# Decoding 4-bit weights with byte-wide masks, in chunks of 1024 and 512 columns

### Which function is being tuned?

```python
# x: [512, 4, 512] f32; lut: [16]; gate_idx, up_idx: [1376, 512] int32; down_idx: [512, 1376] int32
def _ghost_linear(x, idx, lut):
    w = lut[idx]
    return jnp.einsum('bsh,oh->bso', x, w)
gate = _ghost_linear(x, gate_idx, lut)
up = _ghost_linear(x, up_idx, lut)
h = jax.nn.silu(gate) * up
return _ghost_linear(h, down_idx, lut)
```

### What was edited?

Gate and up of a tile become one chunk of 1024 columns; down stays one of 512. The indices are multiplied once by a constant that puts a shifted copy of the 4-bit index into each of the four bytes of the word, and one AND leaves in each byte one bit of the index. Both work in place. The masks of the copies, and the input of the leaves, are then bytes of that word, read as uint8 at a stride of four. Bit 0 comes out as 0 or 2, so the table's differences are halved once. The comparison on GpSimd is gone. The order of the work changes too: gate and up of tiles 0 and 1 are decoded ahead of the tiles, and while TensorE works on tile f the engines decode down of tile f and then gate and up of tile f + 2. The high part and the low part of gate and up are one instruction each, and the high part is made after the last silu of a tile. The waits, buffers and index loads follow that order.

```diff
-        idx_sb = sb("idx_sb", [P, 3, H], i32)
-        bit0 = sb("bit0", [P, 2, H], i32)
-        bits = sb("bits", [P, 3, H], i32)
-        leaf = sb("leaf", [P, 4, H])
-        w32 = sb("w32", [P, 3, H])
-        wgu = sb("wgu", [P, 2, 2, 2, H], f32r)
+        idx_sb = sb("idx_sb", [P, 2, 2 * H], i32)
+        leaf = sb("leaf", [P, 4, 2 * H])
+        w_gu = sb("w_gu", [P, 2, H])
+        wgu0 = sb("wgu0", [P, 2, 2, H], f32r)
+        w_down = sb("w_down", [P, H])
+        wgu1 = sb("wgu1", [P, 2, 2, H], f32r)
         hT = sb("hT", [P, FT, S * L])
         silu = sb("silu", [P, 2, 512])
+        wgu = (wgu0, wgu1)
+        w_ring = (w_gu[:, 0, :], w_gu[:, 1, :], w_down[:])
...
+        SHIFTS = (1, 7, 14, 21)
+        SPREAD = sum(1 << k for k in SHIFTS)
+        BYTE_BITS = sum(1 << (shift + k) for k, shift in enumerate(SHIFTS))
+        LAST = FT - 1
+        FIRST, SECOND = ("gate_up", 0), ("gate_up", 1)
...
+        def buffer(role, kind, parity):
+            if role:
+                return leaf[:, ROLES[parity][role], 0:wide(kind)]
+            return w_gu[:].rearrange("p w n -> p (w n)") if kind == "gate_up" else w_down[:]
+
+        def bit_of(k, kind, parity):
+
+            return idx_sb[:, parity, 0:wide(kind)].bitcast(u8).rearrange("p (n four) -> p n four", four=4)[:, :, k]
...
+                with sp.Fori(0, LAST - 2) as f:
+                    chunk_done("down", f)
+                    load_idx("down", f + 1)
                     store_wd(f)
-                store_wd(FT - 1)
+                    chunk_done("gate_up", f + 2)
+                    load_idx("gate_up", f + 3)
...
-                def leaves(f, c, par, js=range(7), first=False):
-
-                    n7 = f * 21 + 7 * c
-                    parity = (par + c) % 2
-                    act.wait_ge(bits_ready, f * 9 + 3 * c + 1)
+                def leaves(kind, f, js=range(7)):
+
+                    q, parity = nth_chunk(kind, f), side(kind, f)
+                    first = isinstance(f, int) and f == 0
+                    act.wait_ge(bits_ready, q + 1)
                     for j in js:
                         if j == 0:
-                            if not first:
-                                if c < 2:
-                                    act.wait_ge(wlo_ready, f * 2 + c - 1)
-                                else:
-                                    act.wait_ge(wd_stored, f * 16)
+                            if not first and kind == "gate_up":
+                                act.wait_ge(wlo_ready, f)
+                            elif not first:
+                                act.wait_ge(wd_stored, f * 16)
                         elif j in LEAF_AFTER:
-                            act.wait_ge(mux_ready, n7 + LEAF_AFTER[j])
-                        elif not (first and c == 0):
-                            act.wait_ge(mux_ready, n7 - 7 + LEAF_AFTER_LAST[j])
-                        A(buffer(LEAF_ROLE[j], c, parity), bit0[:, parity, :], ACT.Identity,
+                            act.wait_ge(mux_ready, q * 7 + LEAF_AFTER[j])
+                        elif not (kind == "gate_up" and first):
+                            act.wait_ge(mux_ready, q * 7 - 7 + LEAF_AFTER_LAST[j])
+                        A(buffer(LEAF_ROLE[j], kind, parity), bit_of(0, kind, parity), ACT.Identity,
                           bias=table[:, 2 * j:2 * j + 1], scale=table_gap[:, j:j + 1]).then_inc(leaf_ready, 1)
-                        if j == 3 and c:
-                            act.wait_ge(mux_ready, n7)
-                            if not first and not isinstance(f, int) or isinstance(f, int) and f >= 2:
-                                act.wait_ge(gate_up_out, f * 4 - 4)
-                            A(wgu[:, par, c - 1, 0, :], w32[:, c - 1, :], ACT.Copy).then_inc(whi_ready, 1)
+
+                def high_part(f, par):
+                    act.wait_ge(mux_ready, nth_chunk("gate_up", f) * 7 + 7)
+                    if not isinstance(f, int) or f >= 2:
+                        act.wait_ge(gate_up_out, f * 4 - 4)
+                    A(wgu[par][:, :, 0, :], w_gu[:], ACT.Copy).then_inc(whi_ready, 1)
...
                 def tile(f, par):
 
-                    for c in range(3):
-                        leaves(f + 1, c, par)
-                        silus(f, c)
+                    leaves("down", f)
+                    silus(f, 0)
+                    leaves("gate_up", f + 2, early)
+                    silus(f, 1)
+                    leaves("gate_up", f + 2, late)
+                    silus(f, 2)
                     silus(f, 3)
-
-                with act.Fori(1, FT - 2, 2) as f:
-                    tile(f, 0)
-                    tile(f + 1, 1)
-                tile(FT - 2, 0)
-                for tb in range(TB):
-                    silus(FT - 1, tb)
+                    high_part(f + 2, par)
+
+                tile(0, 0)
+                with act.Fori(1, LAST - 2, 2) as f:
+                    tile(f, 1)
+                    tile(f + 1, 0)
+                for f in (LAST - 1, LAST):
+                    leaves("down", f)
+                    for tb in range(TB):
+                        silus(f, tb)
...
-                def take_bit(k, f, c, parity):
-
-                    if k == 0:
-                        dve.wait_ge(idx_in[c], f * 16 + 16)
-                    else:
-                        if not (isinstance(f, int) and f == 0 and c == 0):
-                            dve.wait_ge(mux_ready, f * 21 + 7 * c - 7 + 4 + k)
-                    dst = bits[:, k - 1, :] if k else bit0[:, parity, :]
-                    V.tensor_scalar(dst, idx_sb[:, c, :], 1 << k, None, ALU.bitwise_and).then_inc(bits_ready, 1)
-
-                def select(f, c, par, steps=range(7), last=False):
-
-                    parity = (par + c) % 2
-                    f_next, c_next = (f, c + 1) if c < 2 else (f + 1, 0)
+                def spread_bits(kind, f):
+                    parity = side(kind, f)
+                    dve.wait_ge(idx_in[parity], loads_of(kind, f) * 16)
+                    words = idx_sb[:, parity, 0:wide(kind)]
+                    V.tensor_scalar(words, words, float(SPREAD), None, ALU.mult).then_inc(spread_ready, 1)
+
+                def single_bits(kind, f):
+                    words = idx_sb[:, side(kind, f), 0:wide(kind)]
+                    dve.wait_ge(spread_ready, nth_chunk(kind, f) + 1)
+                    V.tensor_scalar(words, words, BYTE_BITS, None, ALU.bitwise_and).then_inc(bits_ready, 1)
+
+                def select(kind, f, steps=range(7), then=None):
+
+                    q, parity = nth_chunk(kind, f), side(kind, f)
                     for m in steps:
                         kept, other, bit = MUX[m]
-                        dve.wait_ge(leaf_ready, f * 21 + 7 * c + MUX_LEAVES[m])
+                        dve.wait_ge(leaf_ready, q * 7 + MUX_LEAVES[m])
+                        if m == 0:
+                            dve.wait_ge(bits_ready, q + 1)
                         if m == 4:
-                            dve.wait_ge(leaf7_ready, f * 3 + c + 1)
+                            dve.wait_ge(leaf7_ready, q + 1)
                         if m in MUX_AFTER:
-                            dve.wait_ge(mux_ready, f * 21 + 7 * c + MUX_AFTER[m])
-                        if bit == 3:
-                            dve.wait_ge(top_ready, f * 3 + c + 1)
-                        else:
-                            dve.wait_ge(bits_ready, f * 9 + 3 * c + bit + 1)
+                            dve.wait_ge(mux_ready, q * 7 + MUX_AFTER[m])
 
                         V.memset(wait_here[:, m:m + 1], 0.0)
-                        V.copy_predicated(buffer(kept, c, parity), bits[:, bit - 1, :], buffer(other, c, parity))\
-                            .then_inc(mux_ready, 1)
-                        if m >= 4 and not last:
-                            take_bit(m - 4, f_next, c_next, 1 - parity)
+                        V.copy_predicated(buffer(kept, kind, parity), bit_of(bit, kind, parity),
+                                          buffer(other, kind, parity)).then_inc(mux_ready, 1)
+                        if m == 2 and then:
+                            spread_bits(*then)
+                        if m == 3 and then:
+                            single_bits(*then)
...
+                MUXES = [(FIRST, (0, 1)), (FIRST, (2, 3)), (FIRST, (4, 5)), (FIRST, (6,)), (SECOND, ()),
+                         (SECOND, (0, 1)), (SECOND, (2, 3)), (SECOND, (4,))]
                 for k in range(2 * S):
                     norm_stats(k)
-                    (f, c), steps = MUXES[k]
-                    select(f, c, f, steps)
+                    chunk, steps = MUXES[k]
+                    select(*chunk, steps, then=("down", 0) if chunk == SECOND else None)
                     norm_shift(k)
                     if k >= 2:
                         x2T_lo(k - 2)
                 x2T_lo(6)
+                select(*SECOND, (5,))
                 x2T_lo(7)
-                select(1, 0, 1)
```

(181 more changed lines are left out.)

62 lines of the change are left out of this document (29 added, 33 removed).

### What does the profiler show before the change?

How to read it: one execution, slowest core, us unless ns; L and a number is a source line. 1 busy time by engine, 2 the same in 40 slices (tenths; PEclk the granted TensorE clock), 3 DMA queues, 4 the chain that set the end, 5 groups by cost and what they waited for, 6 DMA issues and landing times. The chain is left out here.

```text
span 1025.4 us, 12640 instructions
## 1 busy us (share of the span) xinstructions
PE 868.2 (85%) x3824; PEld 627.1 (61%) x3824; DVE 792.2 (77%) x1261; ACT 697.0 (68%) x1082; POOL 578.6 (56%) x557
## 2 busy tenths in 40 slices
PE   5878887887779677786969979599999988899997
PEld 2546644465445565446545557487777777788885
DVE  3487899876998869987679786999999999245553
ACT  3388995788956898559597376777777777133321
POOL 0049966797866979569899641555545555001000
PEclk9898878988689896898888989799999999999999
DMA  7137988689986899867998032111111110132221
GB/s 249 39 98 182 215 182 212 124 221 239 219 205 129 200 235 227 211 136 183 209 271 289 1 103 103 41 48 46 41 41 41 51 41 20 48 106 83 93 72 51
DMA packets 51494, 136.00 MB, mean 133 GB/s; under 512 B 5540, under 2 KB 13860, under 8 KB 42740
## 3 DMA queue, kind: packets, MB, share of 16 engines
q0 software_dynamic: 8064, 58.72, 29.9%
q1 hardware_dynamic: 42016, 76.44, 22.0%
q10 hardware_dynamic: 1364, 0.25, 0.1%
HBM read 57.93 MB, written 81.66 MB: 136 GB/s over the span
## 5 line engine op out<-in xcount | busy, mean ns | idle before, releaser
L1367 POOL TENSOR_TENSOR state<-state,crep 128x512 f32<-128x512 f32 x256 | 350.5, 1651 | 72.3 <-DVE state L1123 72.2
L1123 DVE TENSOR_TENSOR_SCAN state<-decay,banks 128x512 f32<-128x512 f32 x256 | 296.5, 1203 | 73.7 <-PE banks L587 48.8
L660 PE MATMUL banks<-x2T,wgu 128*128 128x512 f32 x1056 | 245.2, 393 | 25.7 <-POOL wgu L1462 25.6
L587 PE MATMUL banks<-ident,scaled 128*128 128x128 f32 x1024 | 174.8, 314 | 82.8 <-DVE state L1123 72.0
L660 PEld LDWEIGHTS banks<-x2T,wgu 128*128 128x128 f32 x1056 | 199.1, 190 | 70.8 <-issue 29.7
L587 PEld LDWEIGHTS banks<-ident,scaled 128*128 128x128 f32 x1024 | 137.7, 162 | 157.5 <-DVE state L1123 69.7
L833 ACT ACTIVATE decay<-delta,negA 128x512 f32<-128x512 f32 x256 | 171.1, 718 | 87.8 <-DVE state L1123 87.3
L822 ACT ACTIVATE scaled<-duT,BT 128x512 f32<-128x512 f32 x256 | 163.5, 715 | 9.8 <-DVE duT L1100 9.8
L943 ACT ACTIVATE leaf<-bit,table,table_gap 128x512 f32<-128x512 int32 x198 | 149.5, 805 | 18.7 <-DVE w L1153 18.5
L1153 DVE COPY_PREDICATED leaf<-bits,leaf 128x512 f32<-128x512 int32 x132 | 119.1, 918 | 3.8 <-issue 3.0
L1502 POOL TENSOR_TENSOR rstd<-vareps,minus_half 128x1 f32<-128x1 f32 x16 | 8.8, 551 | 141.2 <-DVE vareps L1325 141.2
(11 more groups left out here) (134 smaller groups left out, 1192.3 us busy)
## 6 DMA issues: line engine op xcount, KB each, us to landing
y_scratch<-state POOLq DMA_DIRECT2D x52, 1024.0 KB, 9.0
crep<-c_scratch SPq DMA_DIRECT2D x64, 256.0 KB, 5.9
idx_sb<-in_idx SPq DMA_DIRECT2D x33, 256.0 KB, 2.7
xT_sb<-in_xT SPq DMA_DIRECT2D x16, 256.0 KB, 4.7
y_scratch<-u SPq DMA_DIRECT2D x4, 1024.0 KB, 6.3
y_scratch<-state SPq DMA_DIRECT2D x4, 1024.0 KB, 6.4
y_scratch<-y_scratch POOLq DMA_DIRECT2D x4, 1024.0 KB, 12.8
leaf<-x_scratch SPq DMA_DIRECT2D x16, 256.0 KB, 2.8
```

What stands on the lines that cost most here:

```text
L587: last = nc.tensor.transpose(banks[:, k % NB, lc * LQ:(lc + 1) * LQ], scaled[:, g % SR, lc, et * P:(et + 1) * P], ident[:])
L660: last = mm(banks[:, 2 * tb + w, :], wgu[:, par, w, ws, t * P:(t + 1) * P], x2T[:, tb, xs, t, :], start=t == 0 and n == 0, stop=t == HT - ...
L1123: V.tensor_tensor_scan(state[:, g % GR, et, :], decay[:, k % DR_RING, :], banks[:, k % NB, :], 0.0, ALU.mult, ALU.add).then_inc(scan_ready, 1)
L1367: G.tensor_tensor(state[:, g % GR, et, :], state[:, g % GR, et, :], crep[:, g % CR, :], ALU.mult)\
```

### How long did it take before?

| | before |
|---|---|
| median of 3 runs | 1025.33 us |
| the profiled execution | 1027.24 us, span 1025.4 us |
| mean granted TensorE clock | 0.911 |
| PE (TensorE matmul) busy | 868.2 us, 85% |
| DVE (VectorE) busy | 792.2 us, 77% |
| ACT (ScalarE) busy | 697.0 us, 68% |
| POOL (GpSimd) busy | 578.6 us, 56% |

### What was predicted before the run?

VectorE, busy 22.89 of 24 us in steady tiles, was taken to set the pace, not TensorE (22.14). Gap -11, steady tiles -9, clock -1.5, extra decoding +2 gave about -19 us: 1006 us, range 997 to 1018.

### Faster or slower?

Change in run time: -1.6%.

The kernel after the change takes 1008.19 us (median of 4 runs, 1007.89 to 1009.45), before it 1024.71 us (median of 4, 1023.13 to 1025.41). The ratio is 0.9843, with a 95% interval of 0.9826 to 0.986.

What follows compares the result with a forecast made beforehand.

Steps and rivals of the forecast that it cites:

- The gap between tiles 0 and 1: Between tiles 0 and 1: decoding gate and up of tile 1 before TensorE starts removes most of 11.5 us, summed as -11.
- The price: Ahead of tile 0's end: four half-width units of decoding instead of three cost 1 to 3 us, summed as +2.
- the lowered clock behind the gap: Behind the gap between tiles 0 and 1: about 1.5 us of lowered clock goes away, summed as -1.5.
- The steady tile: Steady feed-forward tiles: 22 to 23 us a tile against TensorE's 22.1; about 9 of 14.1 us of waits come back.
- VectorE's own work: Steady tile: VectorE's work on copies, extractions, products and small things falls from 20.4 to 18 us.
- the new wait of some 2 us: Steady tile: a new wait of some 2 us where ScalarE makes the high part ahead of the next leaves.
- copies stretched beside GpSimd: Steady tile: VectorE's copies that meet GpSimd's subtraction stay stretched, about 3 us a tile.
- The price of a copy of 1024 columns: VectorE's masked copies: two thirds of a 0.64 us slot proportional to columns, so 1024 columns estimated at 1.18 us.
- The prediction's way to a slower kernel: VectorE's tile: stride-four byte masks or 1024-column leaves in series make it 25 us or more, about 1032 us; slower 0.07.
- the comparison goes off an engine with room: GpSimd: its comparison is dropped from an engine with room; no time given to this in the sum.
- Order and width as a gain: Tile 1 decoded ahead: -11 and -1.5 us, +2 price; 1024-column copies at 1.18 us enter the steady tile's -9.

### Why was the prediction right, and which step of it failed?

**The main cause.** Most of the 16.5 us comes from GpSimd's comparison, which the change drops. Standing in front of GpSimd's two other instructions, the last leaf of a chunk and the low part of the weights, it pushed both onto copies of VectorE, which sets the pace of a tile and is held up while they run. Put back into the kernel after, with a result that nobody reads, the comparison took the tile from 22.7 to 24.7 us and the time from 1008.2 to 1026.4 us, back to where the kernel was before. Put back into a kernel that has the byte masks alone, in the old order and in chunks of 512 columns, it took the tile from 22.2 to 23.4 us and the time from 1003.8 to 1019.9 us. The rest adds up by runs: VectorE's shorter work on the bits, with one small GpSimd instruction less per chunk, is worth about 4 us (1023.7, the kernel before beside that run, to 1019.9), the comparison 16 us (to 1003.8), and the new order with the wide chunks costs 4.4 us (to 1008.2). That makes 15.4 us of the 16.5; from one group of runs to the next the kernel before itself took 1023.7 to 1024.9 us.

**The time and its direction** were right: 1006 us was predicted, 997 to 1018 as the range, and 1008.2 us was measured. In part that is luck: the gain came for the most part from a step to which the prediction gave no time.

**The gap between tiles 0 and 1.** The prediction had decoding tile 1 ahead close most of a wait of 11.5 us, with 1 to 3 us given back in the norm. The wait did fall to 2.53 us, and the norm stage grew from 43.8 to 46.8 us. But against the kernel with the masks alone the norm stage grew by 7.4 us (39.4 to 46.8) while tile 0 and its gap shrank by 6.8 us (33.1 to 26.3). With tile 1 decoded after the norm, and all else as in after, the norm stage took 40.4 us, the gap 13.8 us and the kernel 1012.1 us. So the head start by itself is worth 3.9 us, and more than half of what it takes out of the gap goes into the norm, where VectorE's copies wait for ScalarE's leaves between the norm's own steps. The price was mis-sized: 6.4 us in that run, not 2. The 1.5 us that the prediction took off for the lowered clock behind the gap aren't there: the granted clock of tile 1's first 10 us was 0.72 with tile 1 decoded late and 0.84 in after, yet tiles 1 to 10 took 229.5 and 229.6 us. In the norm, where TensorE waited anew, the head start lowered the mean granted clock from 0.92 to 0.85.

**The steady tile.** Predicted were 22 to 23 us and 9 us saved; 22.7 us was measured, and tiles 1 to 10 took 229.6 us instead of 240.3. VectorE's own work was forecast at 18 us and came to 18.8 (the tile less its wait and its stretched parts), and the new wait of some 2 us ahead of the down leaves came as forecast, with 2.17 us. Of the 3 us kept for copies stretched beside GpSimd 1.7 us came: the two in the steady tile cost 0.8 us (1.55 where a copy beside no GpSimd work takes 0.75) and 0.9 us (2.23 against 1.36). The two misses offset each other. The price of a copy of 1024 columns doesn't follow from its premise either: two thirds of a slot of 0.64 us in proportion to the columns give 1.07 us, not 1.18, and 1.25 us was measured, so nearly the whole slot grows with the columns. The prediction's way to a slower kernel, byte masks or wide leaves that bring the tile to 25 us or more, did not come about: the slot of a copy of 512 columns is 0.65 us with a byte mask, where it was 0.64, and the tile stayed below 23 us. (By the prediction's own terms a tile of 25 us gives about 1027 us, not 1032.)

**The step that failed.** The prediction noted that the comparison goes off an engine with room, and gave it no term in the sum. GpSimd did have room: it was busy 12.3 us of 24. What the prediction didn't ask is what stood behind the comparison in GpSimd's queue. The last leaf and the low part did, and a copy on VectorE that meets either of them is held up until it is over. With the comparison put back into after they began 1.4 to 2.9 us later: the low part out of a stretch in which VectorE waits onto a copy (2.91 us instead of 1.55), the wide leaf onto a second copy (2.15 instead of 1.41). What the comparison itself held up at the start of the chunk (2.17 us) was no more than the leaf had held up in its place (2.23 us). The Trainium skill, "SBUF — State Buffer", section "Who interferes with whom", states that a VectorE instruction with two SBUF inputs contends with a GpSimd instruction that reads SBUF, and calls the contention for their shared ports an exclusive lock. For the low part the traces agree: a copy that met it near its start took 2.91 us where 0.76 is the free one, and the low part took 2.40 us. For the whole of the comparison they do not: a copy that began 0.14 us into one of 1.49 us took 1.10 us, and the next one, wholly inside it, 0.78 us. The measurement decides, within what the recorded span of a GpSimd instruction tells: the comparison holds VectorE up at its start only, and most of its harm is its place in the queue.

**Order and width as a gain.** The prediction credited the order with more than half of its sum. With the masks alone the kernel took 1003.8 us, so the order is not needed for the gain. Nor does it absorb load: with the comparison and a second AND per chunk put into the kernel after, it took 1040.4 us. TensorE can't refill a bank before VectorE has multiplied it, so being two tiles ahead with weights doesn't free it from VectorE's pace. The order and the width cost 4.4 us by the medians and 5.6 us by the stages of the two profiled executions. Of these 3.9 us lie in tiles 1 to 10 (229.6 against 225.7 us), where the new waits for the leaves stand, 0.6 us in the norm and tile 0 together, and 1.1 us in the second stage, where the granted clock was lower at the start (0.81 against 0.89) for a reason that isn't shown. When ScalarE made the high part after four leaves, tiles 1 to 10 took 226.0 us, and the kernel 1005.8 us, whose interval overlaps that of after.

**What stays open.** Chunks of 1024 columns in the old order, or of 512 in the new one, were not tried, so the 4.4 us are not split between width and order. That the comparison acts through the place of the two instructions behind it is read from the durations of copies (2.1 of 2.0 us in one kernel, 1.25 of 1.2 in the other); a comparison placed behind them was not tried. VectorE's share of the 4 us was not separated from that of the small GpSimd instruction.

### What carries over to other kernels?

Before writing off an instruction on an engine with room, look at what is queued behind it and which of the busy engine's instructions that will meet: 4.3 to 4.5 us per tile of work on an engine that was busy half of the time cost 1.2 to 2.0 us per tile here. When a change combines cheaper work with a new order, run the cheaper work alone: it was the better kernel by 4.4 us. And a head start that is fed through a stage with a tight chain of its own must be priced in that stage: here the norm grew by 6.4 us for a gap that shrank by 11.3.

### What did the runs show of the hardware?

- GpSimd's instructions differ in how they hold up VectorE's copies under a mask. The subtraction (low part) and the leaf with per-partition scalars hold a copy up until they end: a copy of 512 columns that began 0.27 us into a low part of 2.59 us took 2.93 us where 0.76 is the free one, and a copy of 1024 columns that began 0.22 us into a leaf of 1.20 us took 2.23 us where 1.36 is. The comparison with a constant held up only the copy at its start, by 0.34 us at 512 columns (1.10 against 0.76, in a comparison of 1.49 us) and 0.8 us at 1024 (2.17 against 1.36, in one of 2.77 us), and left the next at 0.78 us.
- A copy of 512 columns takes 0.76 us with a uint8 mask read at a stride of four, and 0.74 to 0.77 us with an int32 mask in the kernel before (slots of 0.65 and 0.64 us): the narrow, strided mask costs nothing that matters.
- GpSimd is slowed too: in otherwise equal kernels the low part of 512 columns takes 1.75 us on average with the comparison in the queue and 1.39 us without it, and the last leaf 1.04 against 0.77 us.
- In the norm of after TensorE waited 3.44 us for VectorE. The granted clock of the next 5 us was 0.50, the lower of its two levels (1.2 GHz of 2.4), and two products took 2.08 us where they take 1.02 at the higher level.
